# DLRM tower, batch 512: indices of the first tile fetched alone, dense features read from a transposed array

**Profile.** How to read it: one execution, slowest core, us unless ns; L and a number is a source line. 1 busy time by engine, 2 the same in 40 slices (tenths; PEclk the granted TensorE clock), 3 DMA queues, 4 the chain that set the end, 5 groups by cost and what they waited for, 6 DMA issues and landing times.

```text
span 128.7 us, 3605 instructions
## 1 busy us (share of the span) xinstructions
PE 101.5 (79%) x1579; PEld 89.8 (70%) x1579; DVE 55.1 (43%) x135; ACT 39.5 (31%) x75; POOL 79.6 (62%) x84
## 2 busy tenths in 40 slices
PE   5936999579999029999886899669799099939893
PEld 5925788367997028899774799548589098738691
DVE  1466999890499602513702421640250304321111
ACT  0048197750974100421411511313042040301120
POOL 2187788887887877787878777877778784000000
PEclk9996899977999955999999999976999959995999
DMA  3999998987239932221212131112212121000000
GB/s 55 221 253 246 256 232 231 271 246 222 61 109 209 248 74 64 63 67 41 61 46 65 45 87 47 55 41 66 57 50 61 41 66 41 5 0 0 5 0 1
DMA packets 7332, 12.90 MB, mean 100 GB/s; under 512 B 2617, under 2 KB 3641, under 8 KB 7317
## 3 DMA queue, kind: packets, MB, share of 16 engines
q1 hardware_dynamic: 4181, 7.52, 23.2%
q0 software_dynamic: 2464, 5.05, 14.6%
q10 hardware_dynamic: 672, 0.11, 0.6%
HBM read 12.67 MB, written 0.00 MB: 98 GB/s over the span
## 4 chain that ended last, share of the span: by engine, by line
POOL 40%; PE 27%; issue 19%; DMA 11%; POOLq 1%; DVE 1%
POOL e L263 40%; DMA e<-tbl,idx 7%; PE ps_t L484 6%; PE ps_g L515 5%; DMA idx<-ids_gather 4%; PE ps_h L525 3%; PE ps_x L484 3%; PE ps_h L559 3%; PE ps_t L536 2%; PE ps_h L570 2%; PE ps_x L493 1%; PE ps_g L547 1%; POOLq L117 1%; PE ps_h L577 1%; PE ps_t L493 0%
## 5 line engine op out<-in xcount | busy, mean ns | idle before, releaser
L263 POOL DMA_INDIRECT e<-tbl,idx x77 | 78.8, 1024 | 27.8 <-issue 22.6
L515 PE MATMUL ps_g<-eT 128*32 128x27 f32 x1024 | 13.9, 204 | 11.0 <-issue 9.9
L372 DVE TENSOR_SCALAR one_hot<-chunk_of 125x512 fp32r<-125x512 f32 (+2 forms) x72 | 21.3, 366 | 0.0
L515 PEld LDWEIGHTS ps_g<-eT 128*32 128x32 f32 x1024 | 12.3, 119 | 12.9 <-issue 11.4
L493 PE MATMUL ps_x<-ident,e 128*128 128x128 f32 x72 | 11.2, 284 | 8.0 <-DMA e<-tbl,idx 8.0
L278 ACT COPY eT<-ps_x 128x512 f32<-128x512 f32 (+3 forms) x13 | 10.2, 819 | 18.6 <-PE ps_x L493 18.6
L559 PE MATMUL ps_h<-pairs,wp 104*128 104x128 f32 x128 | 15.2, 277 | 0.6 <-DVE pairs L407 0.6
L559 PEld LDWEIGHTS ps_h<-pairs,wp 104*128 104x128 f32 x128 | 14.6, 192 | 1.1 <-ACT pairs L295 1.0
L493 PEld LDWEIGHTS ps_x<-ident,e 128*128 128x128 f32 x72 | 8.6, 145 | 9.3 <-issue 9.2
L484 PE MATMUL ps_x<-one_hot,table_hi 125*128 125x256 f32 (+2 forms) x48 | 10.8, 371 | 3.7 <-ACT table_hi L318 3.3
L379 DVE TENSOR_TENSOR table_lo<-table,table_hi 125x1024 fp32r<-125x1024 f32 x7 | 8.5, 1216 | 7.8 <-ACT table_hi L318 7.8
(11 more groups left out here) (40 smaller groups left out, 92.2 us busy)
## 6 DMA issues: line engine op xcount, KB each, us to landing
table<-tbl SPq DMA_DIRECT2D x7, 448.0 KB
ids_all<-ids_one_hot SPq DMA_DIRECT2D x7, 256.0 KB, 4.4
e<-tbl,idx POOLq DMA_INDIRECT x77, 2.5
wp<-w_pairs SPq DMA_DIRECT2D x1, 832.0 KB
wd<-w_dense SPq DMA_DIRECT2D x1, 512.0 KB, 7.0
w2s<-w SPq DMA_DIRECT2D x1, 512.0 KB
table<-tbl SPq DMA_DIRECT2D x7, 52.0 KB
e<-dense SPq DMA_DIRECT2D x3, 64.0 KB, 2.2
```

Source lines behind the costliest of these rows:

```text
L263: pool.indirect_dma_start(e[:, m, :], None, tables[GATHERED_TABLES[m - 1]], bass.IndirectOffsetOnAxis(ap=idx[:, t, m - 1:m].bitcast(U32), ...
L372: last = dve.tensor_scalar(one_hot[u % RING][:, c, 0:samples], chunk_of[:, n, at:at + samples], float(c), None, ALU.is_equal)
L515: last = pe.matmul(ps_g[half][q * PAD:(q + 1) * PAD, j * N_FEATURES:(j + 1) * N_FEATURES], eT[:, s, :], eT[:, s, 0:N_FEATURES], start=True ...
```

**Timings so far.**

| | before |
|---|---|
| time, median of 3 runs (range) | 130.5 us (129.57 to 130.81) |
| profiled execution, its span | 128.7 us |
| GpSimd busy | 79.6 us (62%), 84 instructions |
| TensorE busy | 101.5 us (79%) |
| VectorE, ScalarE busy | 55.1 us (43%), 39.5 us (31%) |
| L263, 77 gathers on GpSimd | 78.8 us busy, 1024 ns each; idle before them 27.8 us, of which 22.6 us "issue" |
| chain of waits | GpSimd 40%, TensorE 27%, issue 19%, DMA 11% |
| DMA queue of ScalarE (q10) | 672 packets, 0.11 MB |

**Computes.**

```python
def reference(r_dense_features, ids, tbl_0, ..., W_top1, b_top1, W_top2, b_top2, W_top3):
    def _L0_rec_ref(dense_features, sparse_features):
        F = NUM_SPARSE + 1                                   # 27
        combined = jnp.concatenate([dense_features[:, None, :], sparse_features], axis=1)
        interactions = jnp.einsum('bfd,bgd->bfg', combined, combined)
        iu, ju = jnp.triu_indices(F, k=1)
        interactions_flat = interactions[:, iu, ju]
        return jnp.concatenate([dense_features, interactions_flat], axis=1)
    e = jnp.stack([tbl_0[ids[:, 0]], ..., tbl_25[ids[:, 25]]], axis=1)
    z = _L0_rec_ref(r_dense_features, e)
    h = jnp.concatenate([z, r_dense_features], axis=1)       # 607 wide
    h = jnp.maximum(h @ W_top1 + b_top1, 0.0)                # 512
    h = jnp.maximum(h @ W_top2 + b_top2, 0.0)                # 256
    return h @ W_top3
```

**Change tried.** The indices of the first tile get a DMA of their own, and those of the other three tiles another, which is waited for ahead of the second tile's gathers. The host hands over the dense features transposed (features x batch), and one DMA of 256 KB loads them all at the start, in place of four of 64 KB. The dense features leave `e`, its first group and its transposes; ScalarE copies a tile's columns to slot 0 of `eT` (`dense_slot`). `dense_part` reads the loaded array instead of `eT`, and both its halves stand between `grams(t, 0)` and `grams(t, 1)`. The semaphore that told of the dense part's reads of `eT` is replaced by that of the Gram products.

```diff
-    moved = 1 + N_GATHERED
-    groups = [range(a, min(a + GATHER_GROUP, moved)) for a in range(0, moved, GATHER_GROUP)]
+    moved = N_GATHERED
+    starts = [0] + list(range(GATHER_GROUP - 1, moved, GATHER_GROUP))
+    groups = [range(a, b) for a, b in zip(starts, starts[1:] + [moved])]
...
-            for t in range(1, tiles):
-                sp.wait_ge(s_x, move_job(t - 1, 0) + 1)
-                sp.dma_start(e[:, 0, :], dense[t * P:(t + 1) * P, :]).then_inc(s_dense, 16)
...
             for t in range(tiles):
+                if t == 1:
+                    pool.wait_ge(s_idx_rest, 16)
                 for g in range(NG):
...
                         if kind == "move" and t:
-                            act.wait_ge(s_eT_read, t)
+                            act.wait_ge(s_gram, 2 * t)
...
-            act.dma_start(idx[:], ids_gather.rearrange("t p f -> p t f")).then_inc(s_idx, 16)
-            act.dma_start(e[:, 0, :], dense[0:P, :]).then_inc(s_dense, 16)
-
+            def dense_slot(t):
+                if t:
+                    act.wait_ge(s_gram, 2 * t)
+                act.copy(eT[:, :, 0], dense_T[:, t * P:(t + 1) * P]).then_inc(s_dense_slot, 1)
+
+            act.dma_start(idx[:, 0, :], ids_gather[0]).then_inc(s_idx, 16)
+            act.dma_start(dense_T[:], dense_t).then_inc(s_dense, 16)
+            act.dma_start(idx[:, 1:tiles, :], ids_gather[1:tiles].rearrange("t p f -> p t f")).then_inc(s_idx_rest, 16)
+
+            act.wait_ge(s_dense, 16)
+            dense_slot(0)
             act.wait_ge(s_const, 2)
             high_halves(0)
...
                 pairs_out(t)
                 if more:
+                    dense_slot(t + 1)
                     empty(t + 1, 1)
...
-                        if what == 0:
-                            pe.wait_ge(s_dense, 16 * t + 16)
...
                     pe.wait_ge(s_slots, t + 1)
+                    pe.wait_ge(s_dense_slot, t + 1)
...
                 for n in range(2 * half, 2 * half + 2):
-                    last = pe.matmul(ps_h[n // 2][:, n % 2, :], wd_sum[:, n * P:(n + 1) * P], eT[:, :, 0],
+                    pe.matmul(ps_h[n // 2][:, n % 2, :], wd_sum[:, n * P:(n + 1) * P], dense_T[:, t * P:(t + 1) * P],
                                      start=(n % 2 == 0), stop=False, skip_group_check=True)
-                if half == 1:
-                    last.then_inc(s_eT_read, 1)
...
                 grams(t, 0)
-                grams(t, 1)
                 if t == 0:
                     pe.wait_ge(s_wd_sum, 1)
+                    pe.wait_ge(s_dense, 16)
                 dense_part(t, 0)
+                dense_part(t, 1)
+                grams(t, 1)
                 if t == 0:
                     pe.wait_ge(s_zero, 2)
                 turn(t)
-                dense_part(t, 1)
                 pair_turn(t)
...
-        "dense": given["r_dense_features"],
+        "dense_t": given["r_dense_features"].T,
```

More of the change, by code:

```diff
@@ L37, with dlrm_tower @@
 PAIR_ROWS = sum(BLOCK_ROWS)
-def dlrm_tower(nc, dense, ids_gather, ids_one_hot, tables, w_dense, w_pairs, b1, w2, b2, w3, out):
-    batch = dense.shape[0]
+def dlrm_tower(nc, dense_t, ids_gather, ids_one_hot, tables, w_dense, w_pairs, b1, w2, b2, w3, out):
+    batch = dense_t.shape[1]
     tiles = batch // P
@@ L61, in features @@
     def features(t, g):
-        return [m for m in groups[g] if not (m == 1 and looked_up_at(t) > N_ONE_HOT)]
+        return [m for m in groups[g] if not (m == 0 and looked_up_at(t) > N_ONE_HOT)]
     def gathers(t, g):
-        return sum(len([m for m in features(i, g) if m]) for i in range(t + 1))
+        return sum(len(features(i, g)) for i in range(t + 1))
     HALF_BATCH = batch // 2
@@ L114, in slot @@
     def slot(m):
-        return 0 if m == 0 else N_ONE_HOT + m
+        return 1 + N_ONE_HOT + m
     with ExitStack() as ctx:
@@ L138, in dlrm_tower @@
         eT = sb("eT", [P, P, PAD])
+        dense_T = sb("dense_T", [P, batch])
         gram = sb("gram", [P, LANES * BLOCKS, JQ])
@@ L170, in dlrm_tower @@
         s_wd_sum = sem("s_wd_sum")
-        s_eT_read = sem("s_eT_read")
+        s_idx_rest = sem("s_idx_rest")
+        s_dense_slot = sem("s_dense_slot")
         s_gathered = [sem(f"s_gathered{i}") for i in range(NG)]
@@ L208, in copies @@
             group = features(t, what)
-            at = group[1 if what == 0 else 0]
+            at = group[0]
             last = groups[what][-1] + 1
             parts = [(slot(at), at - groups[what][0], last - groups[what][0])]
-            if what == 0:
-                parts.append((0, 0, 1))
             return [(eT[:, :, at:at + b - a].rearrange("p s f -> p f s"), bank[:, a:b, :]) for at, a, b in parts]
@@ L261, in _ @@
                     for m in features(t, g):
[L262 to L266, removed]
+                        pool.indirect_dma_start(
+                            e[:, m, :], None, tables[GATHERED_TABLES[m]],
+                            bass.IndirectOffsetOnAxis(ap=idx[:, t, m:m + 1].bitcast(U32), axis=0),
+                        ).then_inc(s_gathered[g], 16)
         @block.scalar
@@ L360, in empty @@
                         if kind == "move":
-                            dve.wait_ge(s_eT_read, t)
+                            dve.wait_ge(s_gram, 2 * t)
                         for out, in_ in copies(t, kind, what, ps_x[1]):
@@ L662 @@
     out = nc.dram_tensor("y_out", (batch, 1), F32, kind="ExternalOutput").ap()
-    dlrm_tower(nc, ap["dense"], ap["ids_gather"], ap["ids_one_hot"], [ap[f"tbl_{n}"] for n in range(N_TABLES)],
+    dlrm_tower(nc, ap["dense_t"], ap["ids_gather"], ap["ids_one_hot"], [ap[f"tbl_{n}"] for n in range(N_TABLES)],
                ap["w_dense"], ap["w_pairs"], ap["b1"], ap["w2"], ap["b2"], ap["w3"], out)
```

**Predicted.** GpSimd's gathers were taken to set the pace: 2.2 us gained at the first gather, some 0.2 us given back, 0 for the tail, so 130.5 - 2.0 = 128.5 us, range 126.9 to 130.4.

**Effect.** New time over old: 1.0287, so slower.

The changed kernel takes 133.53 us (median of 4 runs, 132.54 to 133.84) against 130.03 us before (129.16 to 130.81): slower, ratio 1.0287 with a 95% interval of 1.0207 to 1.0367. Executions of one and the same kernel on one chip differ by up to 6.3 us (the kernel before took 127.2 to 131.3 us over the chips of this study, the changed one 129.4 to 135.7 us). Ratios and their intervals leave out the slow executions, those over 1.5% above the fastest of their kernel in the same run, while medians and ranges are over all.

A forecast was written before the change was run, and what follows sets the result against it.

The forecast's parts named there:

- The index term: At the start: the first tile's smaller index DMA takes about 2.8 us, so the gathers start 2.2 us earlier.
- slower early gathers: First gathers: slower than the mean, giving back some 0.2 us, which leaves minus 2.0 us at the last gather.
- The term for the tail: Last tile: moving the dense products ahead of the second Gram half sums to 0, give or take 0.5 us.
- The stop in the Gram products: Last tile, TensorE: a 2.05 us issue wait, taken for an instruction fetch running on during the dense products, paying for them.
- The rival: Last tile: Gram stop stays whole, adding 2.0 us, for 130.5 us, or 131.9 with contention; within 1% 0.26, slower 0.06.

**Why the prediction was wrong.**

The forecast was 128.5 us, 2.0 us less than before. Measured were 133.53 us against 130.03 us. The main cause: layer 1 of the last tile ran for most of its length at the lower of TensorE's two clocks and took 6.58 us in place of 3.81 us in the traces.

**What bounds the kernel was right.** The forecast took it that GpSimd sets the pace. Its 77 gathers follow one another with 0.30 us between them to the end and lead to the last tile, whose work on TensorE then sets the end.

**The index term was mis-sized: forecast 2.2 us at the first gather, measured 0.42 us (5.61 against 6.03 us).** The estimate took the 2.2 us of a quiet DMA of 128 pieces and added 0.6 us for traffic. The small DMA took 4.6 us against 5.0 us (4.6 to 4.8 us in the other traces that have it beside the table loads). With those loads held back until it had landed, in one execution, the same DMA took 1.8 us and the gathers started at 2.78 us. So the traffic of the table loads set its time, 2.8 of 4.6 us, and its own size hardly did. The Trainium skill, in DMA: Bandwidth & Descriptors (Anatomy of one DMA — SWDGE (gpsimd) path), puts the part of a DMA that does not depend on its size at about 2.0 us, on a path that GpSimd issues; the 1.8 us seen here on ScalarE's queue is close to that, and the other 2.8 us are what the page's sum of setup and bytes does not hold.

**What was gained at the start did not reach the end.** The forecast took off 0.2 us of the gain for slower early gathers; the whole gain of 0.42 us went, as the last gather started at 106.71 us in place of 106.54 us. Six traces with the changed start (the split index DMA and the early dense load) had the last gather at 105.66 to 107.28 us, three with the old start at 105.87 to 106.60 us. Single gathers of 1.4 to 1.9 us, mostly in the first tile, take it: beyond 0.945 us each, the first 20 gathers lost 4.8 us in the changed kernel and 3.5 us before (3.3 to 4.8 us in the six traces, 3.0 to 3.7 us in the three). With the table loads held back for the first 2 us they lost 1.9 us and the last gather started at 100.89 us, although from 10 to 30 us the DMA engines were as busy as without the hold (a share of 1.05 in both traces). So this time can be won, by 5.8 us in that one execution, but what makes single gathers long stays open.

**The term for the tail, 0 give or take 0.5 us, left out the main cause: TensorE's clock.** The forecast moved the dense products of the last tile away from the places where TensorE waits for VectorE's copies, ahead of the two rounds of transposes of the Gram values (the turn and the pair turn), and priced the empty places at nothing. The step that failed is "their leaving saves next to nothing there". The dense products did fill only waiting time, as said, and taking them out saved nothing. But in filling it they kept TensorE busy. Without them TensorE idles 0.98 us ahead of the turn and 0.76 us ahead of the pair turn; the granted clock, which had fallen to 1.2 GHz at 116 us in both kernels, was back at 2.4 GHz before layer 1 at 120 us in the kernel before, and only after 126 us in the changed one. Layer 1 took 6.58 us in place of 3.81 us. These 2.77 us are 84% of the 3.3 us between the two traces. The Trainium skill, in TensorE: Matmul & The Clock Gate (What's actually happening), says of this clock that "the default state is throttled, and activity releases the throttle"; the rows agree in that the clock came back to 2.4 GHz, in both kernels, behind stretches in which TensorE was busy and not behind the gaps.

How far this is shown: in the six traces whose last tile has something in both gaps (the dense products, whole or packed, or added ones) layer 1 took 3.81 us each time; in the five with empty gaps it took 6.17 to 6.86 us in four and 3.81 us in one. Moving the dense products alone, in the old kernel, gave 6.86 us in its trace, so neither the new loads nor the copy of the dense features into slot 0 of `eT` is needed for it; its three further executions, of 128.8 to 129.7 us at a mean granted clock of 0.93 to 0.95 against 0.895, hardly had it. The slow layers do not all come from a clock that stays down through the gaps: it fell 4.4, 1.8 and 1.7 us ahead of layer 1 in three of the four traces, and in the one with the moved products only behind both gaps, 0.4 us ahead. Six products of no use in the gaps brought the median from 132.45 to 130.05 us side by side, where the kernel before took 129.9 us; the ranges overlap, so the size of 2.4 us is likely, not certain. Over all chips 14 of 16 executions of the changed kernel took more than 131 us, and 2 of 10 with the gaps filled. One further run does not fit so well: with the dense products of the last tile put back into the gaps, packed as they now are, layer 1 took 3.81 us in the trace, but the median stayed at 131.42 us (128.9 to 132.27). The exception, layer 1 at 3.81 us with empty gaps, had its low stretch of the clock from 110.5 to 113.9 us, 5.7 us earlier than in the first trace, in the Gram and dense products, and took 129.6 us: the moment of the fall differs between executions, and what it costs is decided by what runs then. Of the six traces with filled gaps only the first one of the kernel before had a fall of the clock inside the tail, from which it recovered ahead of layer 1; whether the other five had none because of the filling or by chance, they do not tell.

**The stop in the Gram products was read rightly, and worth less.** TensorE pauses in the last tile's Gram products without a wait that the profile shows, and the forecast took the pause to run on while the dense products are worked. It shrank from 2.05 to 1.11 us as 1.16 us of dense products came before it. It ended 4.17 us after the first Gram product before and 4.38 us after, and 4.0 to 4.5 us after it in all ten traces that have it, with 0, 1.16 or 2.00 us of dense products ahead of it; in the eleventh the Gram products ran at the lower clock, and there was none. It behaves as something that runs on its own time, as guessed; that it is a fetch of instructions no run shows.

**The rival had the wrong mechanism.** The forecast's way to no gain was that the stop in the Gram products stays whole behind the dense products, for 130.5 us. It did not stay whole, and the loss came from layer 1.

**What to carry to other kernels.**

Work that fills a wait on TensorE is worth something even when moving it would cost no waiting time: look in the stretches behind the wait for the granted clock, and price the long block of products that follows at both levels (here 3.8 us, and 6.6 to 6.9 us with most of it at the lower one). A small DMA beside large loads takes its time from the loads: holding the loads of the tables (448 KB each) back for 2 us let 10 KB land in 1.8 in place of 4.6 us, where cutting its size to a quarter gave 0.4 us. That one execution took 128.24 us and had its last gather 5.8 us sooner, where the forecast had hoped for 2.0 us. And a kernel whose executions scatter by 4 us needs its own ratio to itself (here 1.0135) before a ratio of 1.01 is believed.

**What the runs showed of the hardware.**

- The same dense products take 397 ns each as the trace has it when they read a column of `eT` with 128 bytes between elements, and 275 ns with packed data, both at the full clock. Four of the former took 1.12 us at 2.4 GHz and 1.06 us at 1.2 GHz, so the clock made no difference to them; eight of the latter took 1.16 us at 2.4 GHz and 1.95 us mostly at 1.2 GHz. The forecast had taken about 2.1 us for eight of either kind. The Trainium skill, in SBUF — State Buffer (Door 1: The DMA port swizzle), says that the memory is read in lines of 16 bytes and that crossing to a new line with each access costs; the trace agrees in kind.
- The clock fell to 1.2 GHz at 116 us in one trace of the changed kernel and at 110.5 us in another of the same kernel, though both ran the same instructions in the same order.
- Of two fillings of the last tile's gaps on one chip, the packed dense products (0.71 and 0.61 us) gave a median of 131.42 us (128.9 to 132.27) and the added products (1.16 and 0.61 us) 129.22 us (128.72 to 129.65), four executions each, with layer 1 at 3.81 us in the trace of each.
